# A pair-wise cross-attention and expert kernel: one slot later for the second batch of expert weights, and filler products while the last pair is normalised

## The chip, the cores and the metric

One Trainium2 chip with its 8 NeuronCores in two dies (cores 0 to 3, cores 4 to 7). Each core runs the same program on one batch element and they exchange nothing. The time is device microseconds of the slowest core. Engines are called as in the profile: PE (TensorE, matrix products), DVE (VectorE), ACT (ScalarE), POOL (GpSimd), SP (SyncE, which issues most DMAs).

## The reference

Per batch element (x is 256x128, the context 1601x128), in float32:

```python
def _L0_xcond_ref(x, latents, shift, scale, ln1_w, ln1_b, ln2_w, ln2_b, Wq, Wkv, Wo):
    x = layer_norm(x, ln1_w, ln1_b)                  # the context, 1601 rows
    lat = layer_norm(latents, ln2_w, ln2_b)          # the 256 tokens
    lat = lat * (1.0 + scale[:, None, :]) + shift[:, None, :]
    q = jnp.einsum('bld,ed->ble', lat, Wq)
    kv = jnp.einsum('bld,ed->ble', jnp.concatenate((x, lat), axis=-2), Wkv)
    k, v = jnp.split(kv, 2, axis=-1)                 # 16 heads of 64
    ...
    w = jax.nn.softmax(logits, axis=-1)
    out = jnp.einsum('bhqk,bhkd->bhqd', w, v)
    return jnp.einsum('ble,de->bld', out, Wo)

def _L0_ffn_ref(x, router_w, gate_up_w, down_w, shared_gate_w, shared_up_w, shared_down_w):
    logits = jnp.einsum('btc,ec->bte', x, router_w)
    top_vals, top_idx = jax.lax.top_k(logits, TOP_K) # 2 of 16 experts
    gates = jax.nn.sigmoid(top_vals)
    ...
    h = jax.nn.silu(gate) * up                       # every expert, 128 wide
    moe = jnp.einsum('ne,nec->nc', w_full, out_all)
    ...
    return moe + shared                              # shared expert, 256 wide

x = x + _L0_xcond_ref(ctx_1024, _layernorm(x, axis=-1), cond_1024, cond_1024, ...)
x = x + _L0_ffn_ref(_layernorm(x, axis=-1), ...)
```

## The kernel before

**Precision.** Large products run in `fp32r` on values split in a high and a low part: `split_product` (L987 to L989) makes three products, low by high, high by high, high by low. So everything that PE multiplies first needs its two parts: ACT (or DVE) writes the high one with a copy, POOL or DVE the low one with a subtraction.

**Attention.** The 16 heads are worked in 8 pairs. The keys of a pair are never formed: the query is multiplied by the key weights (`weigh`, "g"), and a score tile is context columns times g. A pair has KT = 15 tiles of up to 128 rows: 13 of context (k = 0 to 12), then two of tokens. At step (p, k) PE computes the scores of the tile three ahead into one of three `score` banks, does the small work that `slot_uses` has set beside this step, and then adds the value product of tile (p, k) into `o_ps`. ACT takes the exponential twice (L544 in full, L545 rounded to the high part), POOL subtracts the two (L468, `p_lo`); of the very last pair, tiles 117 and 119 get that subtraction from DVE instead (`late_low`, L844, the list `LATE_LOWS`).

**Beside the tiles.** The small work of a step has one of three `misc` banks in turn. For pair p + 1: its query product ("q"), g, and 16 products (L1058 to L1060) whose row maxima DVE reduces (`maximum`, L743) to a shift (`maxima`, `shift`, `latent_shift`: L748 to L771), which must be there before the first scores of that pair. PE fills a bank when DVE or ACT has emptied it. The output of pair p - 1 is projected at k = 3 and 4 (`project`, L1120 and L1121) and added up by DVE (`output`, L779 to L787).

**Expert weights.** There are 18 units (2 of the shared expert, 16 experts) of 128x384 weights. The first ten (`READY`) are split during attention, by DVE, one at each entry of `SPLIT_TILES`: `split_unit` makes the high part (L838) and the low part (L833) from the buffer `first_raw`, which holds five units (`BATCH`). SP loads units 0 to 4 early; the DMA for units 5 to 9 goes into the same buffer, so SP waits for `units_split` to reach 5, and `split_unit(5)` waits for `weights_in`. The other eight units are loaded early and split after attention, by ACT (L646) with POOL and DVE. DVE works its program in the order written: at step (p, k) first the entries of `slot_uses`, then the steps of the latent shift, a late low, and then the split.

**The end of attention.** PE projects the last pair; DVE adds it up and takes mean and variance of each of two token tiles, POOL the inverse root, DVE writes the normalised tokens (L891, semaphore `normed`); PE transposes them (the `use(("yt", t), ...)` loop, L1197), DVE copies them out (L884), PE makes the router's logits (L1201), DVE and POOL find the best two and their gates (L904 to L923) while PE starts on the gate and up products (`gate_up`) of the first units. The weights are transposed (L982), copied by ACT (L673) and DVE (L946), and spread over the partitions by PE (`spread`, L1224). Then all 18 units run through in a loop of `gate_up`, `spread` and `down`.

Of the kernel before, what the change touches and what calls it, by code (L numbers as in the profile page):

```python
# [29 lines left out]
PAIRS = H // 2  # L30
# [3 lines left out]
KT = LATS + CTXS  # L34
# [11 lines left out]
SBANKS = 3  # L46
# [6 lines left out]
NT = PAIRS * KT  # L53
MAXW = COLS // 4 // 2 * 2
MAXR = -(-(SC - 3 * MAXW) // 2) * 2
SPLIT_TILES = [p * KT + k for p in range(2, PAIRS) for k in (11, 14)]

LAG = 5
HIGH_LEAD = 3
# [83 lines left out]
def build(nc, a, out):  # L143
    ctx = ExitStack()
    with ctx:
# [3 lines left out]
        def sb(name, shape, dt=F32):  # L149
            return ctx.enter_context(nc.sbuf_tensor(name, shape, dt))  # L150

        def ps(name, shape):
            return ctx.enter_context(nc.psum_tensor(name, shape, F32))
# [30 lines left out]
        ident_r = sb("ident_r", [P, P], F32R)  # L184
# [34 lines left out]
        g_hi = [sb(f"g_hi{i}", [P, 2, W2H], F32R) for i in range(2)]  # L219
# [35 lines left out]
        score = ps("score", [P, SBANKS, W2H])  # L255
# [430 lines left out]
        def _(dve):  # L686
            link = [0]

            def chain(ins):

                link[0] += 1
                ins.then_inc(dve_order, 1)
                dve.wait_ge(dve_order, link[0])
# [133 lines left out]
            for _, _, j in FIRST_MAX:  # L827
                maximum(0, j)
# [6 lines left out]
            def split_unit(u):  # L835
                if u % BATCH == 0:
                    dve.wait_ge(weights_in, 16 * (u // BATCH + 1))
                chain(nc.vector.tensor_copy(w_hi(u), w_raw(u)))  # L838
                unit_low(u)
# [7 lines left out]
            for p in range(PAIRS):  # L847
                at = slot_uses(p)
                for k in range(KT + 1):
# [19 lines left out]
                    if p == 0 and k == 11:  # L869
                        chain(nc.vector.tensor_copy(acc[:], x_in[:]))  # L870
                    if k < KT and p * KT + k in SPLIT_TILES and SPLIT_TILES.index(p * KT + k) < READY:
                        split_unit(SPLIT_TILES.index(p * KT + k))
                    if p == PAIRS - 2 and k == KT - 1:
# [91 lines left out]
        def _(pe):  # L965
            mm = nc.tensor.matmul

            def use(name, emit):

                i, n = TURNS.turn(name)  # L970
                pe.wait_ge(emptied[i], n)
                emit(misc[:, i, :]).then_inc(filled[i], 1)
# [208 lines left out]
            for p in range(PAIRS):  # L1181
                at = slot_uses(p)
                for k in range(KT):
                    n = p * KT + k + LEAD
# [7 lines left out]
                    beside(u)  # L1192


            for t in range(QT):
                pe.wait_ge(normed, t + 1)
                use(("yt", t), lambda m: nc.tensor.transpose(m[:, 0:P], y[:, t, :], ident[:]))  # L1197

            def route(m):
                for t in range(QT):  # L1200
                    ins = mm(m[:, t * E:t * E + E], y_t[:, t * P:t * P + P], router_t[:], start=True, stop=True)  # L1201
                return ins
# [88 lines left out]
```

## Time and profile before

| | |
|---|---|
| median of 3 runs | 321.88 us (319.27 to 322.28) |
| profiled execution, slowest core | span 313.6 us (cores 310.0 to 313.6) |
| PE, share of the span | 90% |
| DVE | 70% |
| ACT | 64% |
| POOL | 62% |
| mean granted PE clock, cores 0, 2, 5 | 0.989 |
| mean granted PE clock, the other five | 0.981 to 0.982 |

The span is from the first to the last instruction of one core; the time has some microseconds around it. Rows of a timeline are: start, duration (both us from the span's start), engine, line, operation, output and inputs by the program's names with partitions x elements, and in brackets how long the engine had been idle and what ended that. The granted clock is in parts of the full 2.4 GHz. "x2" is two instructions merged in one row, whose duration is then of both. Ends of matrix products are modelled, so the distance from one start to the next is the safer measure of their pace. Unless a group says otherwise, rows are of core 3, the slowest.

### The profile page before, as it was taken

The numbers are of one execution on the slowest core, as the hardware profiler recorded it, in microseconds if no ns is written. First come the engines' busy times: TensorE is split into PE (matmuls) and PEld (weight loads), VectorE is DVE, ScalarE is ACT, GpSimd is POOL, SyncE is SP. The second block draws the span as 40 slices with busy tenths as digits, with TensorE's granted clock in tenths as the row PEclk, the third lists the DMA queues.
The fourth block names the chain that finished last, engine by engine and source line by source line (L and its number), as shares of the span: only waits on it lengthen the run. The fifth ranks groups of instructions, "written<-read, shape, count | busy, mean of one in ns | idle before, by whom it ended". The sixth has DMA issues, their size and how long they took to land.

```text
span 313.6 us, 4380 instructions; the slowest of 8 cores (310.0 to 313.6 us)
## 1 busy us (share of the span) xinstructions
PE 282.6 (90%) x1413; PEld 227.0 (72%) x1413; DVE 219.6 (70%) x443; ACT 200.6 (64%) x408; POOL 195.3 (62%) x203
## 2 busy tenths in 40 slices
PE   1289899999999999989999997999999999759995
PEld 1277577778878887768778775887786887558883
DVE  3676447956783687878876975498669997376652
ACT  2685596587568658845784586457755777835442
POOL 3468486456567765655686677367847988364443
PEclk9999999999999999999999999799999999978999
DMA  8600620000000000000000003000000000000000
GB/s 176 215 2 0 247 81 0 0 2 0 2 0 1 2 1 0 2 0 0 0 3 1 0 2 125 0 1 2 0 0 3 0 0 2 1 0 0 3 0 18
DMA packets 2405, 7.01 MB, mean 22 GB/s; under 512 B 525, under 2 KB 1230, under 8 KB 2254
## 3 DMA queue, kind: packets, MB, share of 16 engines
q1 hardware_dynamic: 1950, 6.60, 6.7%
q8 instruction: 11, 0.18, 0.2%
q10 hardware_dynamic: 432, 0.13, 0.2%
q14 instruction: 12, 0.10, 0.1%
HBM read 6.60 MB, written 0.13 MB: 21 GB/s over the span
## 4 chain that ended last, share of the span: by engine, by line
PE 62%; DVE 23%; ACT 6%; DMA 4%; issue 2%; POOL 1%; ACTq 0%; POOLq 0%; DVEq 0%
DVE part_max L743 10%; PE score L987 8%; PE score L989 7%; PE score L988 7%; PE o_ps L987 6%; PE o_ps L989 6%; PE o_ps L988 6%; PE misc L1058 4%; DVE shifted L765 3%; DVE first_split L833 3%; DMA early<-in_wq_t 3%; PE misc L1121 2%; PE misc L1120 2%; PE misc L987 2%; DMA early<-in_units 2%
## 5 line engine op out<-in xcount | busy, mean ns | idle before, releaser
L468 POOL TENSOR_TENSOR p_lo<-p,p_hi 128x512 fp32r<-128x512 f32 (+1 forms) x118 | 155.5, 1324 | 76.9 <-ACT p_hi L545 63.6
L544 ACT ACTIVATE p<-score 128x512 f32<-128x512 f32 (+1 forms) x120 | 72.1, 601 | 73.3 <-PE score L989 72.3
L743 DVE TENSOR_REDUCE part_max<-misc 128x1 f32<-128x464 f32 (+1 forms) x128 | 75.7, 630 | 13.0 <-PE misc L1058 12.2
L545 ACT ACTIVATE p_hi<-score 128x512 fp32r<-128x512 f32 (+1 forms) x120 | 71.6, 596 | 0.0
L987 PE MATMUL o_ps<-p_hi,keys_split 128*128 128x512 f32 (+1 forms) x120 | 48.9, 408 | 0.0
L987 PE MATMUL score<-g_hi,keys_split 128*128 128x512 f32 (+1 forms) x120 | 47.9, 399 | 1.0 <-DVE g_hi L754 1.0
L989 PE MATMUL o_ps<-p_lo,keys_split 128*128 128x512 f32 (+1 forms) x120 | 47.6, 397 | 0.0
L989 PE MATMUL score<-g_lo,keys_split 128*128 128x512 f32 (+1 forms) x120 | 47.6, 397 | 0.0
L988 PE MATMUL o_ps<-p_hi,keys_split 128*128 128x512 f32 (+1 forms) x120 | 47.5, 396 | 0.0
L988 PE MATMUL score<-g_hi,keys_split 128*128 128x512 f32 (+1 forms) x120 | 47.4, 395 | 0.0
L1058 PE MATMUL misc<-keys_split,g_hi 128*128 128x464 f32 x96 | 34.3, 415 | 0.0
L987 PEld LDWEIGHTS score<-g_hi,keys_split 128*128 128x128 f32 (+1 forms) x120 | 22.2, 185 | 6.9 <-issue 1.5
L989 PEld LDWEIGHTS score<-g_lo,keys_split 128*128 128x128 f32 (+1 forms) x120 | 22.3, 186 | 6.1
L989 PEld LDWEIGHTS o_ps<-p_lo,keys_split 128*128 128x128 f32 (+1 forms) x120 | 22.7, 189 | 5.3
L988 PEld LDWEIGHTS score<-g_hi,keys_split 128*128 128x128 f32 (+1 forms) x120 | 22.3, 186 | 5.7
L987 PEld LDWEIGHTS o_ps<-p_hi,keys_split 128*128 128x128 f32 (+1 forms) x120 | 22.7, 190 | 3.0 <-POOL p_lo L468 0.4
L988 PEld LDWEIGHTS o_ps<-p_hi,keys_split 128*128 128x128 f32 (+1 forms) x120 | 22.8, 190 | 2.8 <-issue 0.2
L718 DVE TENSOR_TENSOR q_lo<-misc,q_hi 64x256 fp32r<-64x256 f32 x32 | 13.5, 422 | 14.3 <-ACT q_hi L509 14.0
L1058 PEld LDWEIGHTS misc<-keys_split,g_hi 128*128 128x128 f32 x96 | 18.2, 193 | 6.4 <-issue 1.4
L491 POOL TENSOR_TENSOR p_lo<-p,p_hi 128x256 fp32r<-128x256 f32 x18 | 13.2, 734 | 15.1 <-ACT p_hi L666 15.1
L718 DVE TENSOR_TENSOR g_lo<-misc,g_hi 128x512 fp32r<-128x512 f32 x16 | 10.4, 686 | 13.5 <-ACT g_hi L509 13.5
L657 ACT ACTIVATE m_all<-score 128x256 f32<-128x256 f32 x18 | 6.7, 380 | 13.1 <-PE score L989 13.1
(196 smaller groups left out, 486.3 us busy)
## 6 DMA issues: line engine op xcount, KB each, us to landing
early<-in_units SPq DMA_DIRECT2D x2, 960.0 KB, 5.6
early<-in_units SPq DMA_DIRECT2D x1, 1536.0 KB, 8.1
early<-in_ctx SPq DMA_DIRECT2D x2, 384.0 KB, 5.2
early<-in_wv SPq DMA_DIRECT2D x1, 512.0 KB, 7.0
early<-in_wo_t SPq DMA_DIRECT2D x1, 512.0 KB, 9.5
early<-in_wk_t SPq DMA_DIRECT2D x1, 448.0 KB, 10.2
early<-in_wq_t SPq DMA_DIRECT2D x1, 448.0 KB, 10.5
x_in<-in_x SPq DMA_DIRECT2D x1, 128.0 KB, 2.9
```

What stands on the lines that cost most here:

```text
L468: nc.gpsimd.tensor_tensor(p_lo[0:k, n % RP, :], p32[0:k, n % R32, :], p_hi[0:k, n % RP, :].bitcast(F32), ALU.subtract).then_inc(lows_done, 1)
L491: nc.gpsimd.tensor_tensor(hidden_lo[:, u % RH, :], hidden[:, u % RH, :], hidden_hi[:, u % RH, :].bitcast(F32), ALU.subtract).then_inc(low_ ...
L544: nc.scalar.activation(p32[0:k, n % R32, :], score[0:k, n % SBANKS, :], ACT.Exp)
L545: nc.scalar.activation(p_hi[0:k, n % RP, :], score[0:k, n % SBANKS, :], ACT.Exp).then_inc(exps_done, 1)
L718: ins = nc.vector.tensor_tensor(dst, src, hi.bitcast(F32), ALU.subtract)
L743: nc.vector.tensor_reduce(part_max[:, j // 4, j % 4:j % 4 + 1], misc[:, i, 0:width], AX.X, ALU.max).then_inc(emptied[i], 1)
L765: ins = nc.vector.tensor_tensor(shifted[:], row.bitcast(F32), hi.bitcast(F32), ALU.add)
L833: nc.vector.tensor_tensor(w_lo(u), w_raw(u), w_hi(u).bitcast(F32), ALU.subtract).then_inc(units_split, 1)
L987: mm(dst, lo, x_hi, start=start, stop=False)
L988: mm(dst, hi, x_hi, start=False, stop=False)
L989: return mm(dst, hi, x_lo, start=False, stop=stop)
L1058: return mm(m[:, 0:MAXW], lhs(0), cols_hi[:, SX + MAXW * c:SX + MAXW * (c + 1)], start=True, stop=True)
```

## The change

```diff
@@ -53,7 +53,7 @@
-SPLIT_TILES = [p * KT + k for p in range(2, PAIRS) for k in (11, 14)]
+SPLIT_TILES = [p * KT + k for p in range(2, PAIRS) for k in (11, 14) if (p, k) != (4, 14)]
 
@@ -1192,9 +1192,16 @@
+            def keep_busy(n):
+
+                for _ in range(n):
+                    mm(score[:, SBANKS - 1, :], ident_r[:], g_hi[1][:, 0, :], start=True, stop=True)
+
             for t in range(QT):
+                keep_busy((10, 3)[t])
                 pe.wait_ge(normed, t + 1)
                 use(("yt", t), lambda m: nc.tensor.transpose(m[:, 0:P], y[:, t, :], ident[:]))
+            keep_busy(2)
```

**The splits.** Entries 0 to 9 of `SPLIT_TILES` are used. Before, units 0 to 9 are split at (2, 11), (2, 14), (3, 11), (3, 14), (4, 11), (4, 14), (5, 11), (5, 14), (6, 11), (6, 14). Without (4, 14), units 5 to 8 take the entries at (5, 11) to (6, 14), and unit 9 takes (7, 11). The DMA of units 5 to 9 is issued after unit 4 as before.

On DVE, around the end of pair 4 (first_split is where the parts of a unit go, g_lo the low part of the next query product, part_max the row maxima, rden the projected output):

```order
@@ -140,6 +140,4 @@
 L833 TENSOR_TENSOR first_split<-early,first_split 128x384
 L718 TENSOR_TENSOR g_lo<-misc,g_hi 128x512 x2
-L838 CAST first_split<-early 128x384
-L833 TENSOR_TENSOR first_split<-early,first_split 128x384
 L743 TENSOR_REDUCE part_max<-misc 128x1 x6
 L779 RECIPROCAL rden<-misc 128x2
```

The two instructions between g_lo and the maxima of pair 5 are gone; the program around (5, 11) reads as before, but what it splits there is now the first unit of the second batch.

On DVE, in the last pair, behind the latent shift (L769, L771) and ahead of the two late lows (p_lo):

```order
@@ -200,4 +198,6 @@
 L769 CAST g_hi<-shifted 1x512
 L771 TENSOR_TENSOR g_lo<-shifted,g_hi 1x512
+L838 CAST first_split<-early 128x384
+L833 TENSOR_TENSOR first_split<-early,first_split 128x384
 L844 TENSOR_TENSOR p_lo<-p,p_hi 128x512 x2
 L779 RECIPROCAL rden<-misc 128x2
```

The split of unit 9 stands there now; both late lows come behind it.

**The filler.** PE multiplies `g_hi[1]` by the identity into `score` bank 2 and nobody reads the result. On PE, from the last projection (L1120, L1121) over the transposes of the tokens and the logits to the first gate and up product:

```order
@@ -1029,6 +1029,10 @@
 L1120 MATMUL misc<-m,o_sb 128x129
 L1121 MATMUL misc<-early,o_sb 128x129
-L1197 MATMUL misc<-ident,y 128x128 x2
-L1201 MATMUL misc<-router_t,y_t 128x16 x2
+L1198 MATMUL score<-g_hi,ident_r 128x512 x10
+L1203 MATMUL misc<-ident,y 128x128
+L1198 MATMUL score<-g_hi,ident_r 128x512 x3
+L1203 MATMUL misc<-ident,y 128x128
+L1198 MATMUL score<-g_hi,ident_r 128x512 x2
+L1208 MATMUL misc<-router_t,y_t 128x16 x2
```

Ten products stand ahead of the wait for the first token tile, three ahead of that for the second, two ahead of that for the logits. ACT and SP are as before, and so is POOL.

## Rows read from the trace of the kernel before

**Rows 1.** The page's first line: span and number of instructions.

```profile
span 313.6 us, 4380 instructions; the slowest of 8 cores (310.0 to 313.6 us)
```

**Rows 2.** The chain that ended last, 184 to 196: start, us, what.

```profile
187.48 5.65 DMA early<-in_units
```

**Rows 3.** Timeline of DVE around the transfer.

```profile
193.15 0.48 DVE L838 CAST first_split<-early 128x384 fp32r<-128x384 f32 x1 [2.55 <-DMA early<-in_units]
```

**Rows 4.** Timeline of PE, in pair 2 and at the end of pair 4.

```profile
135.44 0.39 PE L1059 MATMUL misc<-keys_split,g_hi 128*128 128x256 f32 x1 [1.49 <-DVE part_max L743]
...
192.35 0.39 PE L989 MATMUL score<-g_lo,keys_split 128*128 128x512 f32 x1
192.58 0.37 PE L1058 MATMUL misc<-keys_split,g_hi 128*128 128x464 f32 x1
194.83 0.39 PE L1059 MATMUL misc<-keys_split,g_hi 128*128 128x256 f32 x1 [1.88 <-DVE part_max L743]
...
198.54 0.63 PE L989 MATMUL o_ps<-p_lo,keys_split 128*128 128x512 f32 x1
```

**Rows 5.** Windows of core 0: us, engines' busy time, PE clock, DMA share, GB/s.

```profile
193.00:203.00 10.00, 9.76 (x53) 8.45 (x54) 6.84 (x16) 4.26 (x8) 4.62 (x4) 1.00 0.00 0
```

**Rows 6.** Timeline of DVE: first step of the latent shift, pairs 1 to 5.

```profile
84.86 1.68 DVE L765 TENSOR_TENSOR shifted<-g_hi 1x512 f32<-1x512 f32 x1
...
113.24 1.68 DVE L765 TENSOR_TENSOR shifted<-g_hi 1x512 f32<-1x512 f32 x1
...
145.51 1.68 DVE L765 TENSOR_TENSOR shifted<-g_hi 1x512 f32<-1x512 f32 x1
...
174.37 1.68 DVE L765 TENSOR_TENSOR shifted<-g_hi 1x512 f32<-1x512 f32 x1
...
206.46 1.68 DVE L765 TENSOR_TENSOR shifted<-g_hi 1x512 f32<-1x512 f32 x1
```

**Rows 7.** The same step on core 0, pairs 4 and 5.

```profile
172.78 1.68 DVE L765 TENSOR_TENSOR shifted<-g_hi 1x512 f32<-1x512 f32 x1
...
203.31 1.68 DVE L765 TENSOR_TENSOR shifted<-g_hi 1x512 f32<-1x512 f32 x1
```

**Rows 8.** Timeline of PE, from the last projection to the first spread.

```profile
272.95 0.39 PE L1121 MATMUL misc<-early,o_sb 128*128 128x129 f32 x2
...
276.05 0.33 PE L1197 MATMUL misc<-ident,y 128*128 128x128 f32 x1 [2.71 <-DVE y L891]
...
278.23 1.03 PE L1201 MATMUL misc<-router_t,y_t 128*128 128x16 f32 x4 [0.38 <-DVE y_t L884]
...
284.93 0.50 PE L1224 MATMUL o_ps<-weight_t,wk_all 64*128 64x256 f32 x2
```

**Rows 9.** Windows of core 3: PE, PEld, DVE, ACT, POOL busy, PE clock.

```profile
278.00:285.00 7.00, 6.77 (x31) 6.49 (x31) 4.36 (x23) 2.34 (x8) 2.56 (x4) 0.51 0.00 0
285.30:310.00 24.70, 24.40 (x154) 20.02 (x152) 14.54 (x35) 11.00 (x32) 11.72 (x16) 1.00 0.00 1
```

**Rows 10.** Instructions of the tile first_split: duration ns, min/median/max.

```profile
L838 DVE CAST first_split<-early x10: 336/904/1450, 127.9 to 244.8; 128x384 fp32r<-128x384 f32 x10
L833 DVE TENSOR_TENSOR first_split<-early,first_split x10: 559/1546/1642, 129.2 to 246.3; 128x384 fp32r<-128x384 f32 x10
```

**Rows 11.** Timeline of DVE, POOL and PE in the last pair.

```profile
266.08 1.20 DVE L844 TENSOR_TENSOR p_lo<-p,p_hi 128x512 fp32r<-128x512 f32 x1 [1.76 <-ACT p_hi L545]
...
267.52 1.29 POOL L468 TENSOR_TENSOR p_lo<-p,p_hi 128x512 fp32r<-128x512 f32 x1 [0.79 <-ACT p_hi L545]
...
268.25 0.40 PE L987 MATMUL o_ps<-p_hi,keys_split 65*128 65x512 f32 x1
```

**Rows 12.** Timeline of DVE and ACT, logits to the routing weights.

```profile
279.30 0.19 DVE L904 COPY logits<-misc 128x32 f32<-128x32 f32 x1 [0.46 <-PE misc L1201]
...
283.75 0.38 ACT L673 ACTIVATE weight_t<-misc 64x256 fp32r<-64x256 f32 x1 [0.76 <-PE misc L982]
284.16 0.42 DVE L946 TENSOR_TENSOR weight_t<-misc,weight_t 32x256 fp32r<-32x256 f32 x1 [0.71 <-ACT weight_t L673]
```

## The prediction

> **What bounds the kernel now.** I started with the page: the slowest core's span is 313.6 us [rows 1], and PE is the engine that is nearly always busy and leads the chain of waits. So PE at its full clock sets the pace, and a change pays where PE idles or runs at the lower clock. The chain of waits names one place before the end where no engine works: a transfer of 5.65 us at 187.48 [rows 2]. The DVE timeline shows who is caught: the split of unit 5 (L838), written at tile (4, 14), starts at 193.15 after 2.55 us of idling for that transfer [rows 3]. Behind it on DVE stand the row maxima of pair 5, which free the misc banks that PE fills in between its score products. PE's timeline shows the result: L1059 at 194.83 after 1.88 us of idling [rows 4]. Then a second loss: a 512-column product that took 0.39 us at 192.35, with the next one 0.23 us behind it, takes 0.63 at 198.54. So the clock went to its lower level (1.2 GHz instead of 2.4) after that idle. The windows of core 0 over the same stretch show a clock of 1.00 all through [rows 5]; an idle of 1.49 us at 135.44 in pair 2 [rows 4] left the clock of core 3 up.
>
> The price of both is read from one landmark per pair, the first step of the latent shift (L765), row to row [rows 6]. With no unit split in between it comes after 113.24 - 84.86 = 28.38 us; with two splits and no transfer waited for after 174.37 - 145.51 = 28.86; across the transfer after 206.46 - 174.37 = 32.09. On core 0 the same stretch takes 203.31 - 172.78 = 30.53 [rows 7]. So the stall costs about 2.1 us against the undisturbed pair, and the lost clock 1.56 more.
>
> The second bad stretch is the end of attention. PE issues its last projection at 272.95, then waits for the normalised tokens until 276.05 and works little until the logits at 278.23 [rows 8]; the windows show a clock of 0.51 from 278 to 285, and 1.00 from 285.3 to 310, where PE is busy for 24.40 of 24.70 us [rows 9]. What PE gains ahead of 285 is kept to the end.
>
> **Part 1: unit 5 leaves (4, 14).** The transfer is still issued when unit 4 is split, just before 187.48, lands 5.65 us later [rows 2], and is first waited for at (5, 11). That is one pair period after unit 4's split, so some 25 us after the issue: the transfer is covered by the whole of pair 5's score work with 19 us to spare, and would cost again only if it took over four times as long. The maxima of pair 5 then start as soon as g_lo is written, and PE has its banks. Only one unit is split in that pair, so I expect between 28.38 and 28.86 us; I take 28.4, since the removed split is the one that stood ahead of the maxima. Gain on core 3: 32.09 - 28.4 = 3.7 us. Bounds: 3.2 (period 28.86) and 3.7; on a core or in an execution that kept its clock 30.53 - 28.4 = 2.1.
>
> **Part 2: all later units slide one slot, and unit 9 lands at (7, 11).** Pairs 5 and 6 keep two splits. New is one split in pair 7, behind the last latent shift, ahead of the two late lows (L844). Ten such splits stand in the trace [rows 10]: the cast takes 0.34 to 1.45 us (median 0.90), the subtraction 0.56 to 1.64 (median 1.55), long while POOL is busy; together 0.9, 2.45 or 3.1. DVE finished the shift 1.76 us before L844 starts at 266.08, at 264.32 [rows 11]. With 2.45 us of split behind it the late low starts at 266.8, with 3.1 at 267.4; it took 1.20 us, so it ends between 268.0 and 268.6, and PE takes that tile at 268.25. So by itself it is just covered. But POOL starts its own low of the next tile at 267.52, and a DVE and a POOL subtraction that meet stretch each other. POOL's ends at 268.81, and PE, whose three products of a tile start 0.23 us apart, wants it from 268.95: a slip of POOL reaches the end. I take +0.5, the middle of what the meeting can cost. Bounds: 0 (the split takes its cheap form and is over before the late low's input is there) and +1.2 (both late lows slip by half a microsecond or more, up to what L844 took in all).
>
> The Trainium skill ("SBUF — State Buffer", on the shared port pair) says that a DVE instruction in a 2-port mode and a GpSimd instruction exclude each other for a whole instruction. The trace agrees as far as it goes, with casts of one shape at 0.34 and at 1.45 us; by that rule alone POOL's low would wait for the whole late low, up to 0.8 us instead of 0.5, and the sum would be 0.3 worse.
>
> **Part 3: the filler.** Fifteen 128x512 products into score bank 2, which nobody reads by then. At the full clock each takes 0.23 us. Ten: 273.2 to 275.5, over before the tokens at 276.05. Three (0.7 us) behind the first transpose are over at 276.9, and two (0.5 us) behind the second end about where the logits start, at 278.23, since that transpose now stands between the two. So the filler itself costs 0 to 0.1 us, as long as the clock is up when it starts. Nothing else is queued behind it on PE; DVE, ACT and POOL don't wait for it. At half the rate ten would take 4.6 us and push the tokens by 1.7.
>
> If the clock then stays up, the gain is less than half of the 7 us at 0.51, since DVE and ACT carry the routing. The four logit products take about 1.0 us at the lower clock; I give them 0.6, so L904 at 279.30 comes 0.4 earlier [rows 12]. The top-2 chain on DVE and POOL is unchanged. ACT's copy of the weights at 283.75 waited 0.76 us for PE, whose gate-up products ran at half rate; that wait goes. Together L946 moves from 284.16 by about 1.1. It ended at 284.58 and PE used it at 284.93 [rows 8]; this gap of 0.35 was PE finishing gate-up unit 3, and shrinks to about 0.05. Sum: 0.4 + 0.76 + 0.3 = 1.4 us (rounded down). From there PE is full, so 1.4 us stays. Bounds: 0 (clock lost all the same) and 1.8.
>
> **Sum.** -3.7 + 0.5 - 1.4 = -4.6 us: a span of 309.0 on core 3. The kernel's median is 321.88, 8.3 above this profiled span; I keep that difference, so 317.3 us, 1.4% less.
>
> **Rivals.**
> A. The forecast, 317.3 us: chance 0.52.
> B. The clock is lost at the end all the same. For it: even with the filler PE has a gap of 0.5 us before 276.05, one behind 276.9 up to the second token tile, and 0.8 around the logits (128x16 products), with little between them, and the stall in pair 4 took the clock on core 3 and not on core 0. Against it: 1.49 us was harmless. Then the term of 1.4 is 0: 321.88 - 3.7 + 0.5 = 318.7. Chance 0.24. The Trainium skill ("TensorE: Matmul & The Clock Gate", Part 4) says that PE transposes don't count as PE work for the clock; the two between the fillers would then be idle time too, and by it the sum would be this 318.7. No row here separates a transpose from the rest.
> C. The stall goes but the clock was not the slowest core's loss in a typical execution (the runs span 319.27 to 322.28, and core 0 lost only 30.53 - 28.4): gain 2.1 instead of 3.7, 321.88 - 2.1 + 0.5 - 1.4 = 318.9. Chance 0.15. It also covers that maxima still wait for something else in pair 4.
> D. More than forecast: unit 9 is free and the end gives 1.8: 321.88 - 3.7 - 1.8 = 316.4. Chance 0.05.
> E. Slower: the clock in the full tail. The filler and the changed rhythm put PE at its lower level after 285. That stretch is PE's for 24.4 us [rows 9], and each microsecond at half rate costs 0.5. The 4.6 us are used up when it stays low for 9.2 us in the tail; two spells as long as the present 7 us cost 7.0, and the time is 321.88 - 4.6 + 7.0 = 324.3. Against it: the clock came back after about 7 us of steady work even now, and stayed. Chance 0.04. The Trainium skill (same page, Part 1) describes a peak-current limit for three or more busy cores of a die that would act there, most of all with more dense work; here eight cores are busy and the stretch reads 1.00, so the trace disagrees.
>
> **How the numbers follow.** The likeliest case gives 317.3. D is the lower edge, with the doubt on the 8.3 us taking it to 315.8; B and C both lie under 319.0, and with unit 9 at its upper bound (+0.7) B reaches 319.4. Range 315.8 to 319.5; outside are E and combinations of B and C. A measurement tells about 1% from no change, so faster means under 318.7: A and D, and some half of B and a fifth of C, 0.70. Same: the rest of B and C, 0.26. Slower: 0.04.
>
> **What would show it.** Right: no DMA in DVE's waits for first_split; L765 of pair 5 about 28.4 us after that of pair 4, on all cores alike; no slice with a lower clock around 200 us; L838 after L771 near 261 us and PE waiting 0.3 to 0.7 us more for p_lo; PE clock 1.00 from the filler to the end, logits under 0.7 us, L946 about 6.6 us after the second token tile's normalisation starts instead of 7.7. Wrong: a period above 28.9, a clock of 0.5 anywhere after 270, or a filler that ends behind its token tile.

## The result and the profile after

| | before | after |
|---|---|---|
| median, measured side by side | 320.98 us (319.27 to 322.28, 4 runs) | 316.81 us (315.6 to 317.14, 4 runs) |
| profiled execution, slowest core | 313.6 us (core 3) | 315.3 us (core 1) |
| core 3 in that execution | 313.6 us | 308.4 us |

The ratio is 0.9857 (95% interval 0.9819 to 0.9895): 1.4% less time. Some executions of the later sets had two or more cores at a mean clock of 0.82 to 0.91, whichever kernel ran (3 of 7, 1 of 6, 4 of 6 and 3 of 6 in experiments 1 to 4, and 5 of the 11 of before beside them); they are left out of all that follows, and the others are called undisturbed.

The first view is the one by cores, and it looks odd: the slowest core of the profiled execution takes longer than before, though the median fell. Columns: span and mean granted PE clock.

```profile
core 0: 313.9 us, clock 0.998
core 1: 315.3 us, clock 0.998
```

Cores 2 to 7 read 307.2 to 309.0. So six cores are 2.8 to 5.2 us shorter than before, and cores 0 and 1 have something that no core of the profiled execution before had. It is taken up under "The late cores"; first the places that the change touches, on core 3.

**The end of pair 4.** DVE's timeline, to be laid beside [rows 3]:

```profile
189.10 1.29 DVE L718 TENSOR_TENSOR g_lo<-misc,g_hi 128x512 fp32r<-128x512 f32 x2 [1.86 <-ACT g_hi L509]
190.97 1.19 DVE L743 TENSOR_REDUCE part_max<-misc 128x1 f32<-128x464 f32 x2 [0.58 <-PE misc L1058]
```

No split and no transfer stand between g_lo and the row maxima. The DMA of units 5 to 9 is issued at 187.27 (SP's queue), as before behind unit 4, and lands after 5.8 us; unit 5 is split 20 us after that, and what DVE waits for before it is the next query product, not the DMA:

```profile
211.38 1.73 DVE L718 TENSOR_TENSOR q_lo<-misc,q_hi 64x256 fp32r<-64x256 f32 x4 [1.07 <-ACT q_hi L509]
213.15 0.91 DVE L838 CAST first_split<-early 128x384 fp32r<-128x384 f32 x1
```

The landmark of [rows 6], the first step of the latent shift, pairs 4 and 5:

```profile
174.16 1.68 DVE L765 TENSOR_TENSOR shifted<-g_hi 1x512 f32<-1x512 f32 x1
...
202.54 1.68 DVE L765 TENSOR_TENSOR shifted<-g_hi 1x512 f32<-1x512 f32 x1
```

That is 28.38 us, against 32.09 before, and all eight cores read 28.38 or 28.39 (before 30.28 to 32.11).

**The last pair.** The new split and the late lows on DVE, then the low on POOL and the products on PE around it, beside [rows 11]:

```profile
260.34 0.34 DVE L838 CAST first_split<-early 128x384 fp32r<-128x384 f32 x1
260.71 1.54 DVE L833 TENSOR_TENSOR first_split<-early,first_split 128x384 fp32r<-128x384 f32 x1
262.18 1.78 DVE L844 TENSOR_TENSOR p_lo<-p,p_hi 128x512 fp32r<-128x512 f32 x1
```

```profile
263.61 1.50 POOL L468 TENSOR_TENSOR p_lo<-p,p_hi 128x512 fp32r<-128x512 f32 x1 [0.20 <-ACT p_hi L545]
```

```profile
264.34 0.40 PE L987 MATMUL o_ps<-p_hi,keys_split 65*128 65x512 f32 x1
...
265.16 0.50 PE L987 MATMUL o_ps<-p_hi,keys_split 128*128 128x512 f32 x1
```

The late low takes 1.78 us instead of 1.20 and still ends in time. POOL's low of the tile behind takes 1.50 instead of 1.29 and ends at 265.11; PE starts the next tile at 265.16, 0.82 us after the one before it; in the kernel before it was 0.70 (268.25 in [rows 11], and 268.95). From the last L765 to the first normalised tokens (L891) every core now needs 16.01 to 16.04 us instead of 15.87 to 15.89: 0.15 us more.

**The end of attention.** Before, PE waited for the first token tile for 2.71 us ([rows 8]) and then for the second:

```profile
277.52 0.33 PE L1197 MATMUL misc<-ident,y 128*128 128x128 f32 x1 [1.14 <-DVE y L891]
```

PE's timeline after:

```profile
269.33 2.54 PE L1198 MATMUL score<-g_hi,ident_r 128*128 128x512 f32 x10
272.30 0.33 PE L1203 MATMUL misc<-ident,y 128*128 128x128 f32 x1 [0.42 <-DVE y L891]
272.38 0.94 PE L1198 MATMUL score<-g_hi,ident_r 128*128 128x512 f32 x3
273.77 0.33 PE L1203 MATMUL misc<-ident,y 128*128 128x128 f32 x1 [0.44 <-DVE y L891]
273.86 0.71 PE L1198 MATMUL score<-g_hi,ident_r 128*128 128x512 f32 x2
274.49 0.62 PE L1208 MATMUL misc<-router_t,y_t 128*128 128x16 f32 x4
...
279.80 0.50 PE L1231 MATMUL o_ps<-weight_t,wk_all 64*128 64x256 f32 x2 [0.59 <-DVE weight_t L946]
```

The gaps of 2.71 and 1.14 us are now 0.42 and 0.44, that of 0.38 ahead of the logits is closed, and the logits take 0.62 us instead of 1.03. The first two fillers end 0.4 us ahead of their token tiles. The logits start 0.72 us after the second transpose (0.71 before), so the third filler doesn't hold them up either. The windows beside [rows 9]: the clock stays at its upper level (2.4 GHz) through the routing.

```profile
269.00:276.00 7.00, 6.08 (x34) 4.40 (x33) 5.75 (x24) 3.91 (x10) 5.41 (x7) 1.00 0.00 0
276.00:280.00 4.00, 3.03 (x23) 2.39 (x22) 2.62 (x13) 2.01 (x6) 1.62 (x3) 1.00 0.00 0
280.00:305.00 25.00, 24.52 (x154) 20.06 (x153) 14.96 (x36) 11.20 (x33) 12.27 (x17) 1.00 0.01 1
```

ACT's copy of the weights, which waited 0.76 us for PE in [rows 12], waits for nothing:

```profile
278.74 0.37 ACT L673 ACTIVATE weight_t<-misc 64x256 fp32r<-64x256 f32 x1
```

The new limit is short: the spread waits 0.59 us for L946, so DVE's chain decides here now. In landmarks of core 3, before and after: second token tile to logits 2.85 and 2.44 us, logits to L946 4.86 and 4.19, first token tile to the end of the span 37.94 and 36.50.

**The late cores.** Cores 0 and 1 reach the landmark L765 of the first pair at 57.62 and 58.99 us, the others at 50.85 to 52.71; every later period is the same on all eight to 0.05 us. Counted from the product of `t2k` (L1018), which comes at 10.8 to 12.4 us, it is 46.7 us on those two and 39.9 to 40.6 on the others. So they lose about 6.5 us before the first landmark and nothing after. PE's timeline of core 1, then of core 3, over the first value-weight products:

```profile
22.68 2.07 PE L1006 MATMUL o_ps<-early 64*128 64x128 f32 x8
...
25.76 2.07 PE L1006 MATMUL score<-early 64*128 64x128 f32 x8
```

```profile
22.16 1.16 PE L1006 MATMUL o_ps<-early 64*128 64x128 f32 x8
...
23.87 1.16 PE L1006 MATMUL score<-early 64*128 64x128 f32 x8
```

Eight products of one kind take 2.07 us on core 1 and 1.16 on core 3, group after group (starts 3.07 apart and 1.71); core 1 comes up to the faster pace only near 38 us. Its 256-column products (L1044 and L1045, from 18.98 on) start 0.21 us apart. These are the paces of the two clock levels, as 256-column products on core 3 of the kernel before show, the first two rows at a granted clock of 0.51, the others at 1.00 ([rows 9]):

```profile
281.17 0.41 PE L987 MATMUL score<-y_hi,first_split 128*128 128x256 f32 x1
281.38 0.41 PE L988 MATMUL score<-y_hi,first_split 128*128 128x256 f32 x1
...
286.52 0.28 PE L987 MATMUL score<-y_hi,first_split 128*128 128x256 f32 x1
286.64 0.28 PE L988 MATMUL score<-y_hi,first_split 128*128 128x256 f32 x1
```

The distances are 0.21 and 0.12 us. The granted clock of the stretch in which core 1 is slow says otherwise. Window of core 1:

```profile
20.00:36.00 16.00, 16.00 (x57) 12.75 (x55) 7.33 (x12) 7.25 (x14) 8.72 (x7) 1.00 0.00 1
```

PE is busy for all 16 us at the lower pace, and the record reads 1.00. So the clock that the profile shows can't be trusted at the start of the program; the distance between products can.

This also corrects a number of the prediction. In every execution whose spans are on record, the time is the span of its slowest core plus 1.74 to 1.87 us. So of the 8.3 us that I kept between the profiled span and the median, 1.8 us is that constant and 6.5 us is the size of what a late core loses: the profiled execution of before had none. The spans of the first timed executions of before are not on record, but 22 of the 24 undisturbed ones that ran beside the experiments had a late core.

### The profile page after: what moved, and what is told of

It is laid out like the page before. It is cut to its first block, busy times and chain, and to the rows that moved or that the text cites. A ratio compares the mean times of both kernels' runs of the same rounds, so it can differ in the third digit from the quotient of the medians.

```text
span 315.3 us, 4410 instructions; the slowest of 8 cores (307.2 to 315.3 us)
## 1 busy us (share of the span) xinstructions
PE 288.9 (92%) x1428; PEld 230.7 (73%) x1428; DVE 221.1 (70%) x443; ACT 200.8 (64%) x408; POOL 196.3 (62%) x203
## 4 chain that ended last, share of the span: by engine, by line
PE 65%; DVE 22%; ACT 6%; DMA 3%; issue 2%; POOL 2%; ACTq 0%; POOLq 0%; DVEq 0%
DVE part_max L743 9%; PE score L987 7%; PE score L989 7%; PE score L988 7%; PE o_ps L987 6%; PE o_ps L989 6%; PE o_ps L988 6%; PE misc L1058 5%; DVE shifted L765 3%; DMA early<-in_wq_t 3%; DVE first_split L833 2%; PE misc L1121 2%; PE misc L1120 2%; PE o_ps L1009 2%; PE misc L987 2%
## 5 line engine op out<-in xcount | busy, mean ns | idle before, releaser
L1058 PE MATMUL misc<-keys_split,g_hi 128*128 128x464 f32 x96 | 36.2, 436 | 0.0
L491 POOL TENSOR_TENSOR p_lo<-p,p_hi 128x256 fp32r<-128x256 f32 x18 | 13.2, 734 | 14.1 <-ACT p_hi L666 14.1
L718 DVE TENSOR_TENSOR g_lo<-misc,g_hi 128x512 fp32r<-128x512 f32 x16 | 10.4, 687 | 13.5 <-ACT g_hi L509 13.5
L833 DVE TENSOR_TENSOR first_split<-early,first_split 128x384 fp32r<-128x384 f32 x10 | 15.6, 1564 | 0.3
## 6 DMA issues: line engine op xcount, KB each, us to landing
early<-in_wo_t SPq DMA_DIRECT2D x1, 512.0 KB, 10.1
early<-in_wk_t SPq DMA_DIRECT2D x1, 448.0 KB, 10.8
```

Source lines behind the costliest of these rows:

```text
L491: nc.gpsimd.tensor_tensor(hidden_lo[:, u % RH, :], hidden[:, u % RH, :], hidden_hi[:, u % RH, :].bitcast(F32), ALU.subtract).then_inc(low_ ...
L718: ins = nc.vector.tensor_tensor(dst, src, hi.bitcast(F32), ALU.subtract)
L833: nc.vector.tensor_tensor(w_lo(u), w_raw(u), w_hi(u).bitcast(F32), ALU.subtract).then_inc(units_split, 1)
L1058: return mm(m[:, 0:MAXW], lhs(0), cols_hi[:, SX + MAXW * c:SX + MAXW * (c + 1)], start=True, stop=True)
```

## The experiments

Three sets, each on one chip with its own runs of the kernel before, whose undisturbed executions have medians of 320.57 (6) and 320.29 us (17), and one of 321.62. Experiments 7 to 10 are one execution each. Since late cores come and go, the mechanisms are read from periods between landmarks, and times are compared with that in mind.

**1 and 2. Each half alone.** Kernel before with one part of the change, first the list of splits.

```diff
-SPLIT_TILES = [p * KT + k for p in range(2, PAIRS) for k in (11, 14)]
+SPLIT_TILES = [p * KT + k for p in range(2, PAIRS) for k in (11, 14) if (p, k) != (4, 14)]
```

> Only the list of splits is changed, no filler. Theory 1 (two separate gains: the stall with its lost clock, and the clock at the end): L765 of pair 5 comes 28.4 us after that of pair 4 on every core, from the first tokens' normalisation (L891) to the end it is as before (37.5 to 37.9 us), the lower clock is back at the end for some 6 us, and a core that is at full clock by 22 us has a span of 309.5 to 310.0. Time: 3.0 us under before. Rival (the filler is what pays, and the split only moves the stall to another pair): a period above 29 in pair 5, 6 or 7, and a time within 1 us of before.

Undisturbed runs 317.65, 317.74, 317.89 and 319.73 us, 2.8 us under before by their medians. The period of pair 5 is 28.38 to 28.39 us on all cores and the last pair has its 0.15 us. At the end the clock is lost on all eight cores, but not for as long as expected on all: from the first token tile to the end cores 0, 1, 5 and 6 take 37.6 to 37.8 us, cores 2, 3 and 4 37.0 to 37.1, and core 7 36.7. PE's timeline and the window of core 1:

```profile
271.71 0.33 PE L1197 MATMUL misc<-ident,y 128*128 128x128 f32 x1 [2.71 <-DVE y L891]
273.18 0.44 PE L1197 MATMUL misc<-ident,y 128*128 128x128 f32 x1 [1.14 <-DVE y L891]
274.01 1.03 PE L1201 MATMUL misc<-router_t,y_t 128*128 128x16 f32 x4 [0.38 <-DVE y_t L884]
```

```profile
273.00:280.00 7.00, 6.43 (x29) 6.08 (x30) 4.20 (x24) 2.17 (x7) 2.74 (x4) 0.52 0.00 0
```

The filler alone:

```diff
+            def keep_busy(n):
+                for _ in range(n):
+                    mm(score[:, SBANKS - 1, :], ident_r[:], g_hi[1][:, 0, :], start=True, stop=True)
             for t in range(QT):
+                keep_busy((10, 3)[t])
                 ...
+            keep_busy(2)
```

> Only the filler is added, the list of splits is as before. Theory 1: the transfer still stalls pair 4 (period 30.5 us, or 32.1 on cores that lose the clock), and from L891 to the end it takes 36.1 to 36.5 us instead of 37.5 to 37.9, with the clock at 1.00: 1.4 us under before. Rival (the filler only holds the clock because the stall before it is gone, or its cost eats the gain): L891 to the end 37 us or more, time within 0.5 us of before.

Undisturbed 317.63, 317.78, 317.99, 318.89 and 320.59 us, 2.6 us under before by the medians where 1.4 was expected; which core is late in which execution moves such a number. From the first token tile to the end it is 36.40 to 36.47 us on every core, and the stall is still there (PE's timeline of core 0):

```profile
193.35 0.39 PE L1059 MATMUL misc<-keys_split,g_hi 128*128 128x256 f32 x1 [1.88 <-DVE part_max L743]
```

The period of pair 5 is 30.31 to 30.54 us on seven cores and 32.08 on core 0, and the stretch of the last pair is back at 15.87 to 15.88. So each half does its own work and none of the other's: the split 3.7 or 2.1 us in pair 5 (1.9 on core 2 of before), the filler 1.1 to 1.5 us at the end against the profile of before, and 0.2 to 1.3 against experiment 1. The two do not overlap.

**3 and 4. The late cores taken away.** The kernel after, and the kernel before, with products nobody reads at the start of the program, on PE ahead of four places where it waits.

```diff
+            def warm_up(n):
+                for _ in range(n):
+                    mm(o_ps[:, 1, 0:P], ident_r[:], ident_r[:], start=True, stop=True)
             # 8, 24, 10 and 9 of them, ahead of the waits for t, t2k, the query columns and q_lo
```

> The changed kernel with 51 more 128x128 identity products in the idle times of PE during the first 18 us (8, 24, 10 and 9 of them), into a PSUM bank that is not in use yet. In the trace of the changed kernel cores 0 and 1 make the first value-weight products (L1006, eight of them) in 2.07 us each group, the other six cores in 1.16, and only those two are 6 us late. Theory 2 (in nearly every execution some core's PE stays at the lower clock until about 38 us, and that core sets the time): with PE warmed up ahead of that stage all eight cores take 1.16 us per group, spans are 306 to 309.5 us, and the time is 5.5 to 6.5 us under the changed kernel, 311 us. Rival (the late cores come from something else, a late transfer or the neighbours' load, and show a lower clock only as its result): spans of 313 to 315 us on one or more cores again, time within 1 us of the changed kernel. A second rival: the added products delay the tokens' path; then L1025 starts later than 15.1 us on all cores and the gain is smaller by that.

> The kernel before with the same 51 products in the first 18 us, and nothing of the change. Theory 2: no core is late at 22 us, the slowest core loses the clock in pair 4, the largest span is 312 to 313.6 us, and the time is some 5 us under before, 315.5 us. Then the change is worth 4.6 to 5 us once the start is even (against the run with both), more than the 4.2 measured between the two plain kernels, since a core that is late at the start need not be one that loses the clock in pair 4. Rival: the start has nothing to do with it; the time is within 1 us of before.

With the products, the kernel after ran 312.57 and 312.94 us undisturbed, the kernel before 317.20, 317.46 and 317.59; expected were 311 and 315.5. No core is late in either profile: the L1006 groups take 1.16 us (the first one 1.33 and 1.25 on cores 0 and 4 of after, 1.54 on core 3 of before). The difference of the two, with an even start, is 4.7 us, against the sum of -4.6 in the prediction. What is missing to the expected times fits the second rival: one product takes 0.21 us at this point, so 24 took 5.36, and `t2k` follows only at 13.2 to 13.9 us instead of 10.4 to 12.4 in the profiles of the two plain kernels.

**5. The change again, on another chip.** The kernel after, unchanged.

> The changed kernel once more, as the base for the runs beside it. Theory 2 (a core whose PE stays low at the start sets the time): undisturbed times of 315.6 to 317.2 us with at least one core at 313 to 316, and 311 or less in an execution in which no core is late.

Median 316.56 us (312.42 to 318.28, 12 runs) against 320.29 (314.83 to 321.46, 17 runs): 3.7 us less. The ratio on record, 0.994 (0.9883 to 0.9997), counts only the executions within 1.5% of the fastest of the same kernel. The fastest of before had no late core, so that leaves out the ten of before from 320.15 us up; by it the gain here would be only 1.9 us. I go by the medians of all executions and by the periods. The execution of 312.42 us is the only one of the twelve without a late core, and it is longer than the 311 that was expected. This chip adds a clock level that the first did not show. Windows of core 4, then PE's timeline in the second of them:

```profile
180.00:194.00 14.00, 14.00 (x68) 11.70 (x67) 9.02 (x15) 11.77 (x25) 10.64 (x8) 0.98 0.21 71
194.00:206.50 12.50, 12.50 (x60) 10.97 (x59) 8.87 (x17) 5.93 (x12) 6.42 (x5) 0.81 0.00 1
```

```profile
196.56 0.43 PE L987 MATMUL o_ps<-p_hi,keys_split 128*128 128x512 f32 x1
196.82 0.43 PE L988 MATMUL o_ps<-p_hi,keys_split 128*128 128x512 f32 x1
```

The products start 0.26 us apart instead of 0.23, and the periods of pairs 5 and 6 are 29.5 to 29.7 and 29.3 us on cores 4 to 7 instead of 28.4 and 28.9: 1.5 us lost there, with PE never idle. (On cores 0 to 3 the 0.81 is shorter and the period of pair 5 is 28.6 to 29.2. So seven cores are above the 28.9 that the prediction names as a sign of being wrong, and not through a stall.) The Trainium skill ("TensorE: Matmul & The Clock Gate", Part 1) describes a peak-current limit that takes a whole die to 13/16 of the clock once three of its cores run dense products. 13/16 is 0.8125, and the record reads 0.81; here the trace agrees in the level, though only for a stretch of 12.5 us, while in the first profiles eight dense cores read 1.00. It doesn't agree for the whole die: in experiment 8, on this chip, cores 6 and 7 read 0.81 from 194 to 206 us, and cores 4 and 5, just as busy, 1.00.

**6. The products at the start, cut to the waits.** As experiment 3 with fewer: 6 and 15 small ones ahead of t and t2k, then 5 and 4 that have 256 columns.

```diff
+            def warm_up(n, x=ident_r):
+                for _ in range(n):
+                    mm(o_ps[:, 1, 0:x.shape[1]], ident_r[:], x[:], start=True, stop=True)
             # 6 and 15 as they are, then 5 and 4 with x=lat_hi
```

> As the run with the start filler, but with 6, 15, 5 and 4 products instead of 8, 24, 10 and 9, the last nine of them on 256 columns. In that run all eight cores had left the lower clock by the value weights, but each 128x128 product took 0.21 us there, so that the 24 ran until 13.5 us where the changed kernel starts L1018 at 12.1, and five cores were 1 to 2.5 us later at the first L765 than an on-time core of the changed kernel. Theory 2: the tokens' path is back (L1018 of t2k at 12 us, first L765 at 50.5 to 52.7 us on every core), no core is late, the time is 310.5 to 311.5 us. Rival (the warm-up needs the longer filler): one core or more is late by 6 us again, time 315 to 317 us.

Median 310.23 us (309.89 to 310.99, 6 runs), ratio to the kernel before 0.9799 (0.9739 to 0.9859), where before again counts without its ten longest executions. It beats both kernels: 10.1 us under the median of before and 6.3 under that of after on the same chip, and no core is late in any of the six runs (spans 306.7 to 309.2). PE's timeline of core 3:

```profile
7.56 3.44 PE L1148 MATMUL o_ps<-ident_r 128*128 128x128 f32 x15
10.80 0.73 PE L1018 MATMUL misc<-t2k,early 128*128 128x128 f32 x2
...
17.15 0.28 PE L1044 MATMUL misc<-q_hi,wk_all 128*128 128x256 f32 x1
17.27 0.28 PE L1045 MATMUL misc<-q_lo,wk_all 128*128 128x256 f32 x1
```

The L1044 products are already 0.12 us apart; in the profile of after they start 0.21 us apart on core 3 too (18.73, 18.94, 19.15), so even a core that is not late began at the lower pace. From the product of `t2k` to the first L765 it now takes 38.7 us on every core; the cores of experiment 5 that were in time took 39.9 to 40.5 and its late one 46.6. So the products gain 1.2 us on cores in time too. With them the first L765 comes at 49.54 to 50.55 us. Why some cores stay at the lower pace in the kernels without them was not found.

**7. Unit 5 early in pair 5.** To see whether the 0.15 us of the last pair can be had back.

```diff
-SPLIT_TILES = [p * KT + k for p in range(2, PAIRS) for k in (11, 14) if (p, k) != (4, 14)]
+SPLIT_TILES = sorted([p * KT + k for p in range(2, PAIRS) for k in (11, 14) if (p, k) != (4, 14)] + [5 * KT + 4])
```

> The changed kernel with unit 5 split at (5, 4), so that all ten units are split before pair 7 and unit 9 is back at (6, 14). Theory 1: the 0.15 us that the changed kernel loses between L765 of pair 7 and the tokens' normalisation (16.03 us, before 15.88) was unit 9, so this stretch is 15.88 again; DVE has about 2 us to spare around (5, 4), so the period from pair 4 to pair 5 becomes 28.4 to 28.9. Rival (the 0.15 comes from somewhere else): 16.03 stays. Second rival: the split ahead of the maxima at (5, 4) stalls PE as the one at (4, 14) did, and the period to pair 5 is above 29.5.

One execution, in which no core was late: 311.65 us. The last pair is back at 15.83 to 15.89 us on all cores, so its 0.15 us does come from unit 9. But the periods of pairs 5 and 6 changed shape: core 0 has 29.69 and 28.35 instead of 29.16 and 28.85. With the last pair that is 29.69 + 28.35 + 15.87 = 73.91 against 29.16 + 28.85 + 16.04 = 74.05, a gain of 0.14 us on that core; on core 4 it is 29.86 + 28.99 + 15.83 = 74.68 against 29.51 + 29.31 + 16.03 = 74.85. That is too little to tell in the time of a run. The period of pair 5 is above 29.5 us on all eight cores, which was the sign of the second rival; but this chip's 0.81 level is in it, and against experiment 5 it grew by 0.53 us on core 0, about as much as a second split costs elsewhere (28.86 against 28.38 us). PE has no gap there.

**8. Half the filler.** Kernel after with 5, 1 and 1 products instead of 10, 3 and 2.

```diff
-                keep_busy((10, 3)[t])
+                keep_busy((5, 1)[t])
 ...
-            keep_busy(2)
+            keep_busy(1)
```

> The changed kernel with 5, 1 and 1 filler products instead of 10, 3 and 2: 1.6 us of work in a stretch of about 5.5 us. Theory 1 with the reading that PE has to be mostly busy there: the clock is lost on most cores, from L891 to the end it takes 37.0 to 37.9 us on them, and the logits come 2.85 to 3.0 us after the second normalisation instead of 2.44. Rival (any work in the gap is enough, since the idle stretches are then all under 1.5 us): clock 1.00 and 36.45 us on all cores.

317.32 us. Windows of core 1, then PE's timeline:

```profile
274.00:276.00 2.00, 1.82 (x8) 1.51 (x9) 1.18 (x5) 0.62 (x2) 0.85 (x1) 0.68 0.00 0
276.00:280.00 4.00, 4.00 (x21) 3.94 (x20) 2.81 (x18) 1.07 (x3) 1.69 (x2) 0.50 0.00 0
```

```profile
272.56 0.33 PE L1203 MATMUL misc<-ident,y 128*128 128x128 f32 x1 [1.56 <-DVE y L891]
...
274.03 0.33 PE L1203 MATMUL misc<-ident,y 128*128 128x128 f32 x1 [0.91 <-DVE y L891]
...
274.75 1.03 PE L1208 MATMUL misc<-router_t,y_t 128*128 128x16 f32 x4
```

Five cores (1, 3, 5, 6, 7) are back at 37.6 to 37.8 us from the first token tile to the end and at 2.86 to 3.01 us to the logits, core 2 at 36.84, core 4 at 36.71, core 0 at 36.52. The three others lose the clock too, only later or for less time: core 0 reads 1.00 until after the logits and 0.50 from 284 to 286 us. So with gaps of 1.56 and 0.91 us the clock goes on all eight cores, and on five the whole gain with it; with 0.42 and 0.44 it goes on none. So rival B was a real danger that the size of the filler averts.

**9. Filler made of transposes.** The same places, but 18, 5 and 3 transposes of 128x128.

```diff
-                    mm(score[:, SBANKS - 1, :], ident_r[:], g_hi[1][:, 0, :], start=True, stop=True)
+                    nc.tensor.transpose(score[:, SBANKS - 1, 0:P], m1[:, 0, 0:P], ident[:])
```

> The changed kernel with the filler made of 128x128 float32 transposes on PE, 18, 5 and 3 of them, about as long in sum as the fifteen wide products. By the rule of the Trainium skill (TensorE: Matmul & The Clock Gate, Part 4) that a transpose does not count as work for the clock, the clock is lost as in the kernel before: logits 2.85 to 3.0 us after the second normalisation and 37.0 to 37.9 us from L891 to the end on most cores. If it counts as any other product, 2.44 and 36.45 us on all cores. The run beside it has plain products of the same shape and type, to tell the kind from the width.

317.31 us. PE's timeline of core 3:

```profile
274.09 2.13 PE L1198 MATMUL score<-ident,m 128*128 128x128 f32 x18
276.96 0.33 PE L1203 MATMUL misc<-ident,y 128*128 128x128 f32 x1 [0.75 <-DVE y L891]
```

and its window behind the transposes, with that of core 7:

```profile
275.00:278.00 3.00, 2.09 (x18) 1.61 (x15) 2.37 (x9) 1.95 (x5) 2.95 (x5) 1.00 0.00 0
```

```profile
275.00:278.00 3.00, 3.00 (x20) 3.00 (x18) 2.12 (x14) 0.87 (x3) 1.02 (x1) 0.64 0.00 0
```

Cores 0 to 5 reach the logits in 2.43 to 2.44 us as with the wide filler; cores 6 and 7 dip for some 5 us (0.79 and 0.64 on core 7) and need 2.66 and 2.73. If transposes were idle time to the clock, I would expect all eight to lose it, as they did before and in experiment 1. They held it on six, with gaps of 0.75 and 0.60 us around them. That is one execution, and the gaps are longer than with the wide filler, so whether the transposes or the gaps took the clock of the two other cores is open.

**10. Narrow plain products.** As 9, with a float32 product of 128 columns in place of each transpose.

```diff
-                    nc.tensor.transpose(score[:, SBANKS - 1, 0:P], m1[:, 0, 0:P], ident[:])
+                    mm(score[:, SBANKS - 1, 0:P], ident[:], m1[:, 0, 0:P], start=True, stop=True)
```

> The same as the run with the transposes, with plain float32 products of 128 columns in their place. If the clock holds here and not there, it is the kind that doesn't count; if it is lost in both, it is the width or the type; if it holds in both, the rule plays no part here. I expect it to hold: logits at 2.44 us and 36.45 us from L891 to the end.

316.47 us. PE's timeline of core 3:

```profile
274.19 4.18 PE L1198 MATMUL score<-m,ident 128*128 128x128 f32 x36
278.21 0.27 PE L1203 MATMUL misc<-ident,y 128*128 128x128 f32 x1
```

Each is two products in the trace, so the filler is twice as long as meant: 4.18 us, with no gap before the transpose, which now waits for the filler. The clock held on all eight cores, but the logits came 3.29 to 3.30 us after the second token tile, and the end took 37.2 to 37.4 us instead of 36.5. So this run doesn't tell narrow products from transposes, since the two fillers differ in length as well; it does show what fillers cost that are too long: most of what they were to bring. On core 3 the first transpose starts 1.54 us behind its L891 instead of 0.40, and the second 1.97 us behind instead of 1.07.

## Why the prediction came out as it did

**The forecast and the rivals.** 317.3 us was forecast and 316.81 measured. The forecast started from the 321.88 of three runs; with the fourth the median of before is 320.98, and the same sum would have given 316.4. Either way it lies close by, with some luck, as each median rests on four runs whose late cores vary. Of the rivals, B (clock lost at the end anyway) fell: it was lost on no core with the full filler. C (gain only 2.1 in the middle) holds for a part: cores 0, 2 and 5 of before kept their clock, and experiment 2 has seven such cores. It is the likely reason why the medians differ by 4.2 us and not by the 5.2 of core 3, since the core that ends last need not be one that had lost its clock for long. The spans of before beside experiment 5 fit that: in the four executions of 317.78 to 318.58 us the slowest core has a mean clock of 0.995, in the ten from 320.15 us up 0.980 to 0.987. It was not isolated. E did not come.

**Part 1, unit 5: right in place and size.** Forecast -3.7 us on core 3, measured 32.09 - 28.38 = 3.71, and 28.38 to 28.39 on all eight. On the chip of experiment 5 the period is 28.6 to 29.7, by the third clock level. The transfer is covered as argued, and experiment 1 gets all of it without the filler.

**Part 2, unit 9 in the last pair: the mis-sized term.** Forecast +0.5 us, measured +0.15 (15.87 to 16.03 on core 3; experiment 7 takes it back). The place was right: the late low stretches to 1.78 us and still meets its tile, and POOL's low behind it slips past its product. The size was too large because I took the middle of the bounds. The split took 0.34 + 1.54 us rather than 0.90 + 1.55, so the late low started when its input was there, as before; and POOL's low lost 0.21 us, not half a microsecond. PE's step to the next tile grew by 0.12 us, where the prediction had it wait 0.3 to 0.7 us more.

**Part 3, the filler: right on core 3.** Forecast -1.4 us as 0.4 + 0.76 + 0.3, measured 37.94 - 36.50 = 1.44 as 0.41 (logits) + 0.67 (logits to L946) + 0.36 (behind it). The fillers cost the path nothing. On the other cores of the same two profiles the gain is 1.05 to 1.32 us.

**The sum.** On core 3 -4.6 was forecast and the span went from 313.6 to 308.4, -5.2: -3.71 + 0.16 - 1.44 = -4.99, and 0.19 of an earlier start (first L765 at 52.01 instead of 52.20), which is not the change's.

**The step that failed without harm.** "8.3 above this profiled span; I keep that difference." That came out by luck: it stayed nearly the same only because late cores are about as frequent after (15 of 16 executions) as before (22 of 24). 6.5 of the 8.3 us was no overhead around the span but a second mechanism, worth more than the change, and it stood in none of my rivals. Experiment 6 removes it.

**The rules that the prediction cites.** On the peak-current limit I wrote that the trace disagrees. For the first chip that stands; experiment 5 shows a level of 0.81 on another, so it was too broad; nor does the level take whole dies there. On transposes, which the Trainium skill ("TensorE: Matmul & The Clock Gate", Part 4) says don't count as PE work for the clock, I gave rival B part of its chance. Experiment 9, one execution, speaks against the rule as it would act here: with 18, 5 and 3 transposes the clock held on six cores of eight. On the shared port pair (the Trainium skill, "SBUF — State Buffer", "Who interferes with whom"): the prediction cites the rule for DVE instructions in a 2-port mode; the late low is a `tensor_tensor`, for which the same section states the exclusion when both inputs lie in SBUF. By that rule alone POOL's low would wait for the late low and the sum be 0.3 us worse. POOL's low begins 0.35 us before the late low ends (263.61 and 263.96) and takes 0.21 us longer than before; a full wait would have added 0.35. The late low itself took 1.78 us instead of 1.20. So the trace shows that the two stretch, and leaves open whether one waits for the other; the slip was 0.12 us either way.

## What to carry to other kernels

Move a step whose data is not there yet behind the work that others wait for, and check the place where the chain of such steps ends: it pushed one step into the last pair, and there it cost 0.15 us. A similar collision is left: on every core of both kernels the split at (2, 14), whose data is there, stands ahead of the maxima of pair 3 behind a fuller stretch of DVE, and PE idles 1.48 to 1.49 us (135.44 in [rows 4]). By estimate, moving it is worth up to that; it was not tried. A filler on PE should be sized from the trace to end just before what it waits for: half of it lost the clock, and fillers nearly twice as long (4.18 us in place of 2.54 for the first) put 0.8 us on the path. Before a difference between a profiled span and a median is carried over as a constant, look at the spans of all cores in the timed runs; here it hid a 6.5 us loss at the start that 30 products remove.

## What the runs showed of the hardware

- A core can run PE at the lower pace for 18 us without a gap (core 1, 20 to 38 us, products 0.21 us apart where other cores have 0.12), while the granted clock reads 1.00. By the spans of the cores, only 2 of the 24 undisturbed executions of before that ran beside the experiments, and 1 of the 16 of after, had no late core; which core it is changes from one to the next.
- The lower clock from one idle of 1.9 us is a matter of core and execution. Of the 19 cores with a gap of 1.87 to 1.92 us in the profiles of before, experiment 2 and experiment 4, ten kept a period of 30.5 us and nine had 32.1. The four with 1.62 to 1.67 us all kept the clock (30.3). Core 5 of experiment 4 had 33.49, because its transfer took 6.14 us and PE idled longer:

```profile
196.32 0.48 PE L1059 MATMUL misc<-keys_split,g_hi 128*128 128x256 f32 x1 [3.27 <-DVE part_max L743]
```

- At the lower pace a 128-column `fp32r` product is as long as one of 256 columns, 0.21 to 0.22 us (24 in 5.36 us, and L1044 at 0.21), so there narrow ones are no cheaper to fill with.
- A third level, 0.81, came for up to 12.5 us on one chip and not in the first profile, with the same kernel, and once on two cores of a die (6 and 7) while the other two read 1.00 (experiment 8).
